# First cross-attention of a decoder: turned blocks in runs of six and seven, three turned banks in a ring, plain chunks of 512 keys alone

## The edit

Turned blocks are issued in two runs for each unit, `FRONT` of six and `BACK` of seven. The last 65 keys' plain scores become an item of their own, `plain_tail`, with 128 contraction rows (high and low parts of the queries, each row against the same keys). A ring of three PSUM banks holds in turn the turned blocks, tails, turned maxima, key transposes and sums over the keys (`ST_ITEMS`): each item waits until the item three before it has been read. Plain chunks stay two to a pair of banks (3 to 6), and are issued in three pairs a unit. The context has one bank (7), and is issued in two parts, the second one after the next unit's front run. The orders of ScalarE and VectorE follow.

```diff
+        FRONT, BACK = range(0, 6), range(6, LT)
+        CTX_BANK = PS[:, 7 * 512:8 * 512]
+
+        def keys_due(u):
+
             b, p = divmod(u, PAIRS)
-            return (b + 1, p // 2) if c == 0 and p % 2 == 0 and 0 <= b < B - 1 else None
-
...
+
+        AHEAD = 2
+
+        def plains_after(u):
+
+            return [[n for n in range(PLAINS * (u + 1) + a, PLAINS * (u + 1) + z) if n < PLAINS * UNITS]
+                    for a, z in ((2, 4), (4, 6), (6, 8))]
+
+        ST_ITEMS = [("keys", 0, q) for q in range(4)] + [("tail", 0), ("maxima", 0)]
+        for u in range(UNITS):
+            ST_ITEMS += [("block", LT * u + lt) for lt in FRONT]
+            ST_ITEMS += [("tail", u + 1)] if u + 1 < UNITS else []
+            ST_ITEMS += [("block", LT * u + lt) for lt in BACK]
+            ST_ITEMS += [("maxima", u + 1)] if u + 1 < UNITS else []
+            ST_ITEMS += [("keys", *keys_due(u))] if keys_due(u) else []
+            ST_ITEMS += [("sums", u - 1)] if u else []
+        ST_ITEMS += [("sums", UNITS - 1)]
+        ST_AT = {item: n for n, item in enumerate(ST_ITEMS)}
+
+        def st_bank(*item):
+
+            n = ST_AT[item] % 3
             return PS[:, n * 512:(n + 1) * 512]
 
+        def plain_banks(n):
+
+            return PS[:, (3 + 2 * (n % 2)) * 512:(5 + 2 * (n % 2)) * 512]
+
+        def st_freed(n):
+
+            kind, *at_ = ST_ITEMS[n]
+            return {"keys": lambda: (kl_ready, 4 * at_[0] + at_[1] + 1), "maxima": lambda: (qm_ready, at_[0] + 1),
+                    "block": lambda: (p_ready, at_[0] + 1), "tail": lambda: (tail_read, at_[0] + 1),
+                    "sums": lambda: (norm_done, at_[0] + 1)}[kind]()
...
+            def st_begin(*item):
+                n = ST_AT[item]
+                if n >= 3:
+                    pe.wait_ge(*st_freed(n - 3))
+                return st_bank(*item)
+
...
@@ plain_scores @@
-                if n >= CHUNKS and i == 1:
-                    pe.wait_ge(qm_ready, u)
-                elif n >= 2:
+                if n >= 2:
                     pe.wait_ge(nat_read, n - 1)
...
+            def plain_tail(u):
+                b, p = divmod(u, PAIRS)
+                ps = st_begin("tail", u)
+                if p == 0:
+                    pe.wait_ge(kl_ready, 4 * b + 4)
+                for h in range(2):
+                    for st in range(2):
+                        a = h * 256 + st * P
+                        last = mm(ps[:, a:a + 66], QALL[:, p, b, h, st * P:(st + 1) * P], KH[b % 2][:, 3 * HALF:3 * HALF + 66])
+                last.then_inc(tail_full, 1)
@@ turn_maxima @@
                 pe.wait_ge(mx_ready, u + 1)
-                nc.tensor.transpose(maxima_turned(u), nm[u % 2][:, :], ident[:, :]).then_inc(mt_full, 1)
-
+                ps = st_begin("maxima", u)
+                nc.tensor.transpose(ps[0:4, 0:P], nm[u % 2][:, :], ident[:, :]).then_inc(mt_full, 1)
+            def turned_scores(u, blocks):
                 b, p = divmod(u, PAIRS)
-                if c == 0:
+                if blocks is FRONT:
                     pe.wait_ge(qh_moved[u % 2], 32 * (u // 2 + 1))
                     pe.wait_ge(qm_ready, u + 1)
-                for j in blocks_of(g):
-                    lt = 2 * c + j
-                    w = P if c < 6 else LREST + 1
-                    k = key_block(g, j)
-                    if k >= 2:
-                        pe.wait_ge(p_ready, k - 1)
-                    ps = PS[0:w, k % 2 * 512:(k % 2 + 1) * 512]
+                for lt in blocks:
+                    w = P if lt < LT - 1 else LREST + 1
+                    ps = st_begin("block", LT * u + lt)[0:w, :]
                     mm(ps, KH[b % 2][:, lt * P:lt * P + w], QALL[:, p, b, :, :], True, False)
                     mm(ps, KL[b % 2][0:68, lt * P:lt * P + w], QM[u % 2][0:68, :], False, True).then_inc(st_full, 1)
 
+            def context(u, blocks):
+                if blocks is FRONT and u >= 1:
+                    pe.wait_ge(ctx_read, u)
+                for lt in blocks:
+                    c, j = divmod(lt, 2)
+                    w = P if lt < LT - 1 else LREST
+                    pe.wait_ge(p_ready, LT * u + lt + 1)
                     for h in range(2):
-                        last = mm(CTX_BANK[u % 2][h * D:(h + 1) * D, 0:T], KVR[0:w, b, lt, :],
+                        last = mm(CTX_BANK[h * D:(h + 1) * D, 0:T], KVR[0:w, b, lt, :],
                                   PW[c][0:w, j * HALF + h * T:j * HALF + (h + 1) * T], lt == 0, lt == LT - 1)
-                last.then_inc(ctx_part, 1)
+                    if j == 1 or lt == LT - 1:
+                        last.then_inc(ctx_part, 1)
...
                 pe.wait_ge(acc_step, ADDS * (u + 1))
-                pe.wait_ge(ctx_read, u + 1)
+                ps = st_begin("sums", u)
                 for h in range(2):
-                    last = mm(CTX_BANK[u % 2][h * D:(h + 1) * D, 0:T], ones[:, 0:D], WS[u % 2][:, h * T:(h + 1) * T])
+                    last = mm(ps[h * D:(h + 1) * D, 0:T], ones[:, 0:D], WS[u % 2][:, h * T:(h + 1) * T])
                 last.then_inc(sum_full, 1)
 
-            for s in STEPS:
-                for g in (s, s + 1):
-                    if due(g, -2) is not None:
-                        turn_maxima(due(g, -2))
-                for g in (s, s + 1):
-                    if 0 <= g < G_ALL:
-                        turned_scores(g)
-                    if g == s:
-                        for n in (s + LEAD, s + LEAD + 1):
-                            if 0 <= n < G_ALL:
-                                plain_scores(n)
-                for g in (s, s + 1):
-                    if 0 <= g - 2 < G_ALL:
-                        context(g - 2)
-                    if due(g, 11) is not None:
-                        weight_sums(due(g, 11))
-                for g in (s, s + 1):
-                    if keys_due(g):
-                        keys(*keys_due(g))
+            for n in range(PLAINS):
+                plain_scores(n)
+            plain_tail(0)
+            turn_maxima(0)
+            for n in range(PLAINS, PLAINS + AHEAD):
+                plain_scores(n)
+            for u in range(UNITS):
+                early, middle, late = plains_after(u)
+                turned_scores(u, FRONT)
+                if u + 1 < UNITS:
+                    plain_tail(u + 1)
+                for n in early:
+                    plain_scores(n)
+                if u >= 1:
+                    context(u - 1, BACK)
+                for n in middle:
+                    plain_scores(n)
+                turned_scores(u, BACK)
+                for n in late:
+                    plain_scores(n)
+                if u + 1 < UNITS:
+                    turn_maxima(u + 1)
+                if keys_due(u):
+                    keys(*keys_due(u))
+                if u >= 1:
+                    weight_sums(u - 1)
+                context(u, FRONT)
+            context(UNITS - 1, BACK)
+            weight_sums(UNITS - 1)
             ended(pe, 3)
             for t in range(NT):
...
@@ ScalarE @@
-            def weights(g):
-                u, c = divmod(g, CHUNKS)
-                if u > 0:
-                    act.wait_ge(ctx_part, g - CHUNKS + 1)
-                    if c < 6:
-                        act.wait_ge(acc_step, ADDS * (u - 1) + max(c, 1))
-                    else:
-                        act.wait_ge(acc_step, ADDS * u)
-                rows = P if c < 6 else LREST
-                for j in blocks_of(g):
-                    k = key_block(g, j)
-                    act.wait_ge(st_full, k + 1)
-                    nc.scalar.activation(PW[c][0:rows, j * HALF:(j + 1) * HALF],
-                                         PS[0:rows, k % 2 * 512:(k % 2 + 1) * 512], ACT.Exp).then_inc(p_ready, 1)
+                nc.scalar.activation(KH[b % 2][:, q * HALF:q * HALF + w], st_bank("keys", b, q)[:, 0:w], ACT.Copy).then_inc(kh_ready, 1)
+
+            def weights(u, blocks):
+                for lt in blocks:
+                    c, j = divmod(lt, 2)
+                    if u > 0 and j == 0:
+                        act.wait_ge(ctx_part, CHUNKS * (u - 1) + c + 1)
+                        act.wait_ge(acc_step, ADDS * (u - 1) + (max(c, 1) if c < 6 else ADDS))
+                    rows = P if c < 6 else LREST
+                    act.wait_ge(st_full, LT * u + lt + 1)
+                    nc.scalar.activation(PW[c][0:rows, j * HALF:(j + 1) * HALF], st_bank("block", LT * u + lt)[0:rows, :],
+                                         ACT.Exp).then_inc(p_ready, 1)
             def context_out(u):
                 b, p = divmod(u, PAIRS)
                 act.wait_ge(ctx_part, CHUNKS * (u + 1))
-                nc.scalar.activation(CTX[:, p, b * T:(b + 1) * T], CTX_BANK[u % 2][:, 0:T], ACT.Copy).then_inc(ctx_read, 1)
+                nc.scalar.activation(CTX[:, p, b * T:(b + 1) * T], CTX_BANK[:, 0:T], ACT.Copy).then_inc(ctx_read, 1)
             for q in range(4):
                 keys(0, q)
```

(177 more changed lines are left out.)

## The program it belongs to

```python
q_r = einsum('bshq,hqr->bhsr', q_big, W_qr)
k_r = einsum('bld,hdr->bhlr', kv_r, W_kr)
scores = einsum('bhsr,bhlr->bhsl', q_r, k_r)
attn = softmax(scores, axis=-1)
ctx_c = einsum('bhsl,bld->bhsd', attn, kv_r)     # then w_kc_kv, Wo
```

## Baseline

| | us |
|---|---|
| median of 3 runs | 1421.32 |
| lowest and highest | 1420.14 and 1422.01 |
| the profiled execution's own time | 1411.85 |
| its span in the trace | 1410.0 |
| TensorE busy in the span | 1293.9 (92%) |
| VectorE busy | 807.0 (57%) |
| ScalarE busy | 627.8 (45%) |
| GpSimd busy | 820.4 (58%) |

### One profiled run, no edit

The page is one execution under the profiler, slowest core; times in us unless marked ns, Lnnn a source line. Parts: engine busy times, 40 slices in busy tenths (PEclk is TensorE's granted clock), DMA queues, the critical chain, the costliest instruction groups (busy, mean ns, idle before and its releaser), DMA issues.

```text
span 1410.0 us, 20019 instructions
## 1 busy us (share of the span) xinstructions
PE 1293.9 (92%) x7051; PEld 812.3 (58%) x7051; DVE 807.0 (57%) x1439; ACT 627.8 (45%) x1643; POOL 820.4 (58%) x747
## 2 busy tenths in 40 slices
PE   7999998999999999999998854899899998998993
PEld 4855554555555555555556843444677785546582
DVE  5765656666666666666642444767566313664643
ACT  4721113444444444444441321888766223783151
POOL 1275004889888988888883152889644101562354
PEclk9999997999999999999999877999899998899997
DMA  8401110000000000000005521000000105010173
GB/s 255 132 16 30 38 38 12 9 8 8 9 10 10 8 9 9 8 8 13 8 5 172 157 83 50 1 1 1 1 1 1 27 0 149 17 47 31 46 161 115
DMA packets 67530, 60.09 MB, mean 43 GB/s; under 512 B 19440, under 2 KB 64392, under 8 KB 66920
## 3 DMA queue, kind: packets, MB, share of 16 engines
q1 hardware_dynamic: 64408, 50.56, 13.0%
q0 software_dynamic: 3024, 8.26, 2.6%
HBM read 40.58 MB, written 9.83 MB: 36 GB/s over the span
## 4 chain that ended last, share of the span: by engine, by line
PE 79%; POOL 6%; ACT 5%; DVE 5%; issue 2%; DMA 2%; POOLq 0%; SPq 0%; DVEq 0%; ACTq 0%
PE PS L474 73%; PE PS L482 5%; ACT s_sc L1270 2%; POOL a_m L1935 2%; POOL a_m L1929 2%; DVE s_mx L1660 1%; ACT a_m L1227 1%; POOL e_yg L1983 1%; POOL slot_rows L1915 1%; PE PS L628 1%; DVE HN L1372 1%; DVE pm L1483 1%; POOL PWS L1875 1%; PE PS L657 0%; POOL s_sc L1950 0%
## 5 line engine op out<-in xcount | busy, mean ns | idle before, releaser
L1875 POOL TENSOR_TENSOR PWS<-PWS 128x1024 f32<-128x1024 f32 x160 | 379.8, 2374 | 68.5 <-ACT PWS L1167 52.3
L1167 ACT ACTIVATE PWS<-PS 128x512 f32<-128x512 f32 (+1 forms) x416 | 227.8, 595 | 277.3 <-PE PS L474 264.9
L1483 DVE TENSOR_REDUCE pm<-PS 128x2 f32<-128x1024 f32 x192 | 227.3, 1220 | 76.9 <-PE PS L474 76.5
L474 PE MATMUL PS<-PWS,KVR 128*64 128x256 f32 (+1 forms) x1664 | 206.7, 386 | 0.0
L474 PE MATMUL PS<-QALL,KH 128*128 128x512 f32 (+1 forms) x416 | 187.2, 450 | 1.5 <-ACT PWS L1167 1.5
L474 PE MATMUL PS<-QM,KL 68*128 68x512 f32 (+1 forms) x416 | 165.9, 399 | 0.0
L1950 POOL TENSOR_SCALAR s_sc<-s_sc,s_ri 128x128 f32<-128x128 f32 (+1 forms) x256 | 103.9, 425 | 99.5 <-DVE s_ri L1667 99.5
L474 PEld LDWEIGHTS PS<-PWS,KVR 128*64 128x64 f32 (+1 forms) x1664 | 109.5, 136 | 85.8 <-issue 34.5
L474 PEld LDWEIGHTS PS<-QALL,KH 128*128 128x128 f32 (+1 forms) x416 | 77.6, 186 | 72.2 <-issue 35.9
L1270 ACT ACTIVATE s_sc<-PS,s_nb 128x128 f32<-128x128 f32 (+1 forms) x256 | 104.4, 431 | 4.8 <-DVE s_nb L1663 4.8
L1660 DVE TENSOR_REDUCE s_mx<-PS 128x2 f32<-128x512 f32 (+2 forms) x112 | 65.7, 611 | 52.2 <-PE PS L474 52.0
(11 more groups left out here) (307 smaller groups left out, 2353.8 us busy)
## 6 DMA issues: line engine op xcount, KB each, us to landing
QALL<-qlo SPq DMA_DIRECT2D x32, 128.0 KB, 2.4
QM<-QALL SPq DMA_DIRECT2D x64, 64.0 KB, 2.0
f_w<-in_L_ffn_w_dram SPq DMA_DIRECT2D x2, 2048.0 KB
tile_results<-e_y SPq DMA_DIRECT2D x31, 128.0 KB, 2.6
a_nat<-in_L_attn_w_qkv_dram SPq DMA_DIRECT2D x1, 3072.0 KB, 21.6
x_wq<-in_L_xattn_Wq_dram SPq DMA_DIRECT2D x1, 2048.0 KB, 10.9
x_wo<-in_L_xattn_Wo_dram SPq DMA_DIRECT2D x2, 1024.0 KB, 7.1
a_wo<-in_L_attn_w_o_dram SPq DMA_DIRECT2D x1, 2048.0 KB, 20.3
```

What stands on the lines that cost most here:

```text
L474: return nc.tensor.matmul(o, a, b, start=start, stop=stop, **kw)
L1167: nc.scalar.activation(PW[c][0:rows, j * HALF:(j + 1) * HALF], PS[0:rows, k % 2 * 512:(k % 2 + 1) * 512], ACT.Exp).then_inc(p_ready, 1)
L1483: ins = V.tensor_reduce(pm[u % 2][:, :, i // 3, i % 3], src, AX, ALU.max)
L1875: G.tensor_tensor(ACC[:, :], PW[0][:, :] if i == 0 else ACC[:, :], PW[i + 1][:, :], ALU.add).then_inc(acc_step, 1)
```

## Expected

The prediction took TensorE to bound the stage, never idling. Its terms, -31 + 6 + 22 + 5 - 2.4 us, came to about nothing; with unpriced short waits going too, the likeliest time was 1419 us, range 1398 to 1440 us.

## Timing with the edit

The edit cost 0.71% of the run time.

The changed kernel took 1433.31 us, the kernel before 1421.82 us (medians of 20 runs each). The ratio is 1.0071, with a 95% interval of 1.0054 to 1.0088: slower by 0.7%, with 11.5 us (0.8%) between the medians.

A forecast was written before the change was run, and what follows sets the result against it.

The forecast's parts named there:

- Short waits of TensorE for ScalarE in the old two-bank order go too: In the stage's old two-bank order: TensorE's short waits for ScalarE would vanish; no size given, likeliest time 1419 us.
- worked terms: Over the stage: -31 us for runs, +6 tail, +22 ring wait, +5 ScalarE's lag, -2.4 start; about nothing.
- the likeliest case: Whole kernel after the change: 1419 us, within a range of 1398 to 1440 us.
- Longer runs save about 20 us net: Matmul runs in each unit: fewer changes between matmul shapes save 31 us over 32 units, before tail and lag.
- ScalarE's lag: Behind a run of seven turned blocks: ScalarE's lag adds perhaps 0.15 us a unit, 5 us.
- The price of a run: At each turned run's change of matmul shape: 0.19 us beyond the run's work.
- The count of runs: Per unit: turned runs go from seven to three, context runs from 3.5 to two, plain runs from 3.5 to three.
- The price of the tail: Tail of each unit: four matmuls in sequence, each with its own 128-row weights, cost 0.2 us a unit, 6 us.
- The ring's wait costs 0.5 to 0.8 us a unit, about 22 us: Front run's third block: TensorE arrives after 5.1 us, VectorE has divided an earlier unit's sums only after some 5.9 us.
- strongest way to end slower: Ring's wait reaches 1.3 us in every unit, as each stop also exposes a weight load; time becomes 1435 us.
- The start of the stage saves 2.4 us: Start of the stage: two plain chunks fewer before the first turned block save 2.4 us.
- the chances: Whole kernel: faster by over 0.2% 0.48, within 0.2% 0.14, slower by over 0.2% 0.38.

## Looking back

### Why the prediction was wrong

**The main cause.** The slowdown comes from the ring of three banks: in each unit (one batch entry and pair of heads) the third block of the front run of six turned blocks uses the bank of the sums over the keys of an earlier unit, and that bank is held until VectorE has done two plain maxima, the maximum rows, a 1.75 us reciprocal and a product. TensorE starts that block 0.7 us late, 1.0 us in a unit with a key transpose. With the sums copied to SBUF in 0.42 us, the bank freed by that copy, and reciprocal and product working from SBUF, the kernel took 1408.3 us instead of 1433.3 us, and was 1.1% faster than the kernel before (ratio 0.9889, 0.9861 to 0.9916). In the 29 units after the first two the change without the wait saves 14.0 us, and the wait costs 24.6 us. So the longer runs do save time, and the ring took back more than they saved.

**"Short waits of TensorE for ScalarE in the old two-bank order go too".** This step of the prediction failed. The prediction's worked terms came to about nothing, and this saving, to which it gave no number, was the only reason to put the likeliest case at 1419 us, on the faster side. There was nothing to save: from 300 to 600 us of the kernel before, weight loads waited 17.4 us for ScalarE, but TensorE's matmuls counted as busy for all of the time and waited for no engine, as the prediction itself had said of the stage ("It never idles there"). After the change the same waits grew to 29.5 us, which fits runs of six and seven blocks getting further ahead of ScalarE than a pair of blocks.

**Longer runs save about 20 us net (31 us, less 6 us for the tail and 5 us for ScalarE's lag).** Right in kind, and too large; with the ring's wait it is the mis-sized part of the sum. With the wait removed, the 29 units took 459.6 us against 473.6 us before: 14.0 us, or 0.48 us a unit (0.57 us in those without key transposes), where the prediction has 0.63. The price of a run was near: one run of seven cut in two, for one turned run and one plain run more, cost 0.34 us a unit and 10.3 us in all, where the prediction's 0.19 us for each run gives 0.38. The count of runs was off the other way: the trace shows two turned runs a unit after the change and not three, as the tail follows the front run without a gap or a late start (0.24 us after the last turned matmul). ScalarE's lag was priced too low: about 0.3 us a unit, 9 us, against 5 us, as estimated from the starts of the matmuls in the kernel without the wait. The price of the tail, the last 65 keys' plain scores, was near: it takes 0.48 us now (1.14 us with two chunks, 0.66 us for those alone) and took 0.23 us, so 0.25 us more against 0.2. The terms were not measured one by one, so how the missing 0.15 us a unit divides stays open.

The Trainium skill, TensorEngine Tiling (Array Packing), section "Tiling Modes", says that a change of tiling mode drains TensorE. By that rule the cost falls at the borders between the 128-row, 64-row and 64-column matmuls, and the starts agree: 0.24 us from start to start inside a run, 0.33 us at its head. But they do not show a drain to be the reason. The same 0.34 us stands in the middle of a run of one shape, at its fourth block in the kernel with the sums copied out: the load of its weights waited for ScalarE to free a bank and started only with its matmul; at the head of a run the load starts with its matmul too (409.30 and 409.31 us before), while inside a run it is 0.2 us ahead.

**The ring's wait costs 0.5 to 0.8 us a unit, about 22 us.** The mechanism was right, named with its block and its chain; the size was somewhat too small. Taking the wait out shortened a unit by 0.77 us, and most with key transposes by 1.08 us, 24.6 us over 29 units, or 0.85 us a unit where the prediction took 0.69. The units with key transposes were left out of it: VectorE has a further 0.68 us there, the low parts of the keys, ahead of the division, while the key transposes hold TensorE for only 0.53 us. And a stop costs more than its idle time, as the next turned matmul needs 0.34 us instead of 0.24. The prediction's strongest way to end slower named this last effect and gave 1435 us, close to the 1433.3 us measured. But it took 1.3 us of waiting in every unit, which no unit has; that its time was so near is in part luck.

**The start of the stage saves 2.4 us.** It saved 0.7 us, and the first two units after it took 3.7 us more, because TensorE ran at half clock for longer in the profiled executions: the granted clock was 0.50 up to 230 us and 1.00 from 235 us before, and 0.50 up to 240 us and 1.00 from 245 us after. This is not shown to be an effect of the change. The changed kernel and the three with the sums copied out took 34.0 to 35.4 us for these two units, against 30.4 us in the one profile of before; but the changed kernel with the longer division, whose extra passes come only later, was back at 1.00 by 230 us and took 27.5 us. Why the slow stretch differs in length was not tested. The end of the stage, which the prediction had left out, is 2.4 us shorter.

**The sum.** 24.6 us for the wait and 3.7 us for the first units, less 14.0 us for the runs and 3.1 us for start and end, is +11.2 us; measured were 11.3 us in the stage and 11.5 us between the medians. Against the prediction's sum, the runs saved some 6 us less, the wait cost 2.6 us more, and start, first units and end together came out 3 us worse. The range of 1398 to 1440 us held the time because it was wide; the likeliest case lay on the wrong side, and the chances leaned to faster.

### What to carry to other kernels

A ring of buffers shared by tasks of different kinds can be held up by its slowest holder: before putting a task in it, count when its reader gets there and how long it holds the bank, and let a short copy free it if a slow operation follows (0.42 us of copy against 2.2 us of division was worth 25 us here). Grouping matmuls of one shape was worth about 0.2 us here for each run avoided, so one wait of 0.8 us a unit takes back four of them. A wait of weight loads is not yet a wait of TensorE: look whether the matmuls idle before counting it as a saving. When a sum comes out at zero, a saving without a number of its own is no reason to lean.

### What the runs showed of the hardware

Stops of TensorE of 0.55 and 0.83 us in turn, one a unit, left its granted clock at 1.00. With two further short passes of the reciprocal in the same place the stops became 1.75 and 2.03 us, and after 24 of 29 the matmuls went at half pace, 1.2 instead of 2.4 GHz, for the rest of the front run, the tail and part of the context run (28 context matmuls took 5.45 us instead of 3.25). Most such units came to 20.6 us or more, where the stop alone explains 17.7. After the other five stops, as long as the rest, the clock stayed at 1.00. So 1.2 us more of waiting a unit cost 110 us, of which the waiting itself makes 35 us. The Trainium skill, TensorE: Matmul & The Clock Gate, section "What's actually happening", has the array at 1.2 GHz when idle or cold and at 2.4 GHz when busy or warm; the trace agrees with the two levels, as turned matmuls start 0.43 us apart in stretches granted 0.50 and 0.24 us apart in those granted 1.00.

VectorE's reciprocal of 128x256 elements took 1.75 us both from PSUM and from SBUF, four times the copy or the product of the same size (0.42 us).
